# Attention and binary convolution on one core: half of the layer norm moved into the image loop, and the context product in float32

### What does this kernel compute?

```python
# x: (8, 64, 32, 32); HEADS 8, DIM_HEAD 32, N = 1024
mean, var = jnp.mean(x, 1, keepdims=True), jnp.var(x, 1, keepdims=True)
xn = (x - mean) / jnp.sqrt(var + EPS) * g + b
q, k, v = split(jnp.einsum('bchw,oc->bohw', xn, w_qkv))      # each (8, HEADS, 32, N)
q = q * scale
k = jax.nn.softmax(k, axis=-1)
context = jnp.einsum('bhcn,bhdn->bhcd', k, v)
out = jnp.einsum('bhcd,bhcn->bhdn', context, q)
x = jnp.einsum('bchw,oc->bohw', out, w_out) + b_out[None, :, None, None] + xn

y = conv3x3(jnp.sign(x), jnp.sign(W))                        # 64 -> 64 channels, padding 1
mean, var = jnp.mean(y, (0, 2, 3)), jnp.var(y, (0, 2, 3))
return (y - mean) * gamma / jnp.sqrt(var + BN_EPS) + beta + x
```

### Which lines change?

Only units 0 to 3 (pairs 0 and 1) are normalised before the loop; units 4 to 7 are centred, normalised, split and transposed inside it, one unit per image. The keys for the maximum use the high part of the input alone, with 64 contraction rows per image instead of the stacked 128; from pair 1 on both images of a pair are multiplied half an image at a time, and the two half maxima are joined. `XT` and the context are float32: eight matmuls with 64 output rows, even chunks into one half of the rows and odd chunks into the other, replace eight of 128 rows and eight residual ones, and `e_lo` is gone. `matrix` makes both images of a pair at once. The scaling of `R` moves from ScalarE to VectorE. Pairs 0 and 1 are convolved together, in four tiles, into whole images (pair 0 in the lower half of the partitions, pair 1 in the upper), pairs 2 and 3 one after the other into half-image rows; the stores of pairs 0 and 1 are 256 KB each. The high part of the first two units is made by VectorE, and the constant rows of `S` and `XT` are written by GpSimd once, ahead of use.

```diff
-        x_hi = sb("x_hi", [P, 2, N], bf16)
-        XT = sb("XT", [P, B, CH, 2, C], bf16)
-        e_lo = sb("e_lo", [P, 2, CH, HID], bf16)
+        x_hi = sb("x_hi", [P, PAIRS, N], bf16)
+        XT = sb("XT", [P, B, CH, C])
...
-        k_ps = [banks(0), banks(2)]
+        k_ps = ps[:, 0:2, :]
...
# VectorE, in the loop
-                    row_max(b + 1, 0)
-                    row_max(b + 1, 1)
-                    split_lo(b - 1, 1)
-                split_lo(b, 0)
+            def half_max(q, h, t):
+                dve.wait_ge(k_ready, 4 * q + 2 * h + t + 1)
+                nc.vector.tensor_reduce(mxp[:, h, :, t], k_ps, AX.X, ALU.max).then_inc(max_ready, 1)
...
+            half_max(2, 0, 0)
+            scale_r(0)
+            normalise(6)
+            half_max(2, 0, 1)
+            keep_xt(5)
+            split_lo(6)
...
+            add_input(3, 1, 2)
+            for j in range(B):
+                statistics(j)
...
# TensorE
+            def half_keys(q, h, t):
+                if h == 0 and t == 0:
+                    pe.wait_ge(row_ready, 2 * q)
+                else:
+                    pe.wait_ge(max_ready, 4 * q + 2 * h + t)
+                if t == 0:
+                    wait_hi(pe, 2 * q + h)
+                for d in two:
+                    last = nc.tensor.matmul(k_ps[:, d, :], wk_hi[d * C:d * C + C, t * P:(t + 1) * P],
+                                            x_hi[d * C:d * C + C, q, h * BANK:(h + 1) * BANK], start=True, stop=True)
+                last.then_inc(k_ready, 1)
...
                 for k in range(CH):
-                    nc.tensor.matmul(d_ps, XT[:, b, k].rearrange("p d c -> p (d c)"),
-                                     E[:, b % 2, k, :].bitcast(bf16)[:, 1::2], start=(k == 0), stop=False)
-                for h in two:
-                    pe.wait_ge(elo_ready, 2 * b + h + 1)
-                    for k in range(h * CPB, (h + 1) * CPB):
-                        d = k % 2
-                        last = nc.tensor.matmul(d_ps[d * C:d * C + C, :], XT[:, b, k, 0, :], e_lo[:, b % 2, k, :],
-                                                start=False, stop=(k >= CH - 2))
+                    d = k % 2
+                    last = nc.tensor.matmul(d_ps[d * C:d * C + C, :], XT[:, b, k, :], E[:, b % 2, k, :],
+                                            start=(k < 2), stop=(k >= CH - 2))
                 last.then_inc(d_done, 1)
...
-                for d in two:
-                    for t in range(NT):
-                        last = nc.tensor.matmul(m_ps[:, d * C:(d + 1) * C], wq[:, d, t, :], R[:, t, d, :],
-                                                start=(t == 0), stop=(t == NT - 1))
+                for t in range(NT):
+                    last = nc.tensor.matmul(m_ps, wq[:, t, :], R[:, t].rearrange("p d c -> p (d c)"),
+                                            start=(t == 0), stop=(t == NT - 1))
...
+                for k in range(first, end):
+                    for h in range(HALVES):
+                        for d in two:
+                            for q in two:
+                                last = nc.tensor.matmul(ps[q * C:(q + 1) * C, 2 * d + h, :], *taps(q, h, d, k),
+                                                        start=(k == 0), stop=(k == TAPS - 1))
...
             for b in range(B):
+                pair = b // 2 + 1
                 keys_t(b, 0)
+                if b == 0:
+                    first_keys(1, 0)
+                elif b == 1:
+                    half_keys(1, 0, 1)
+                elif pair < PAIRS:
+                    half_keys(pair, b % 2, 0)
+                if b < AHEAD:
+                    variance(b + AHEAD)
                 keys_t(b, 1)
...
+                if 1 <= b <= AHEAD:
+                    transpose_x(b + AHEAD - 1)
+                if b in (5, 7):
+                    apply_matrix(b // 2 - 2)
                 keys_t(b, 3)
...
+                if b + 1 < AHEAD:
+                    center(b + AHEAD + 1)
...
+                if b % 2 and b < LAST:
+                    pair_rows(pair)
+                if b > 1:
+                    context(b - 1)
+                if b % 2 and b >= 3:
+                    matrix(b // 2 - 1)
+            convolve_first(0, 2)
             project(LAST - 1)
-            matrix(2)
             context(LAST)
             apply_matrix(2)
-            pe.wait_ge(exp_ready, B * GROUPS)
+            convolve_first(2, 4)
             project(LAST)
-            convolve(0)
+            convolve_first(4, 6)
             matrix(3)
-            convolve(1)
+            convolve_first(6, 9)
             apply_matrix(3)
             convolve(2)
             convolve(3)
```

More of the change, by code:

```diff
@@ L205, in _ @@
-            sp.wait_ge(stored, 16 * HALVES * B)
+            for j in range(B):
+                by_pool = j in POOL_PARTS
+                sp.wait_ge(o_pool if by_pool else o_dve, sum((m in POOL_PARTS) == by_pool for m in range(j + 1)))
+                if j in (1, 3):
+                    for q in two:
+                        sp.dma_start(out_d[2 * q + j // 2], OUT[q * C:(q + 1) * C, j - 1:j + 1, :]
+                                     ).then_inc(stored, 16)
+                if j >= 4:
+                    for h in range(HALVES):
+                        sp.dma_start(out_d[j, :, h * BANK:(h + 1) * BANK], OUT[h * C:(h + 1) * C, j, :]
+                                     ).then_inc(stored, 16)
@@ L212, in _, with constant_rows @@
                                     pattern=[[-1, P]], channel_multiplier=1).then_inc(ident_ready, 1)
-            nc.gpsimd.memset(SG[:, :, 0:H + 2:H + 1, :], 0.0).then_inc(sg_zeroed, 1)
-            pool.wait_ge(sg_zeroed, 1)
-            nc.gpsimd.memset(SG[:, :, :, 0:W + 2:W + 1], 0.0).then_inc(sg_zeroed, 1)
+            def constant_rows(first, end, done):
+                for d in two:
+                    for row, value in ((d * C, MINUS_ONES), (C - d * C, 0.0)):
+                        if done:
+                            pool.wait_ge(s_const, done)
+                        nc.gpsimd.memset(S[row:row + 1, 2 * first + d:2 * end:2, :].bitcast(f32), value
+                                         ).then_inc(s_const, 1)
+                        done += 1
             def split_hi(n):
@@ L236, in _ @@
[L236 to L246, removed]
+                nc.gpsimd.tensor_copy(x_hi[:, q, part], XN[:, q, part]).then_inc(hi_ready, 1)
@@ new lines, in _ @@
+            constant_rows(0, 1, 0)
+            nc.gpsimd.memset(XT[:, :, :, 0:1], -1.0).then_inc(xt_const, 1)
+            pool.wait_ge(wkh_ready, 1)
+            for s in two:
+                nc.gpsimd.tensor_copy(wk_max[:, s, :], wk_hi[:]).then_inc(wkm_ready, 1)
+            split_hi(2)
+            split_hi(3)
+            constant_rows(1, PAIRS, 4)
+            split_hi(4)
+            nc.gpsimd.memset(SG[:, :, 0:H + 2:H + 1, :], 0.0).then_inc(sg_zeroed, 1)
+            pool.wait_ge(sg_zeroed, 1)
@@ L270, in keep_xt, with row @@
                 act.wait_ge(xt_done, n + 1)
[L271 to L278, removed]
+                src = xt_ps(n).rearrange("p (k d c) -> p k d c", d=2, c=C)
+                for d in two:
+                    last = nc.scalar.copy(XT[:, 2 * q + d, h * CPB:(h + 1) * CPB, 1:C], src[:, :, d, 1:C])
+                last.then_inc(xt_act, 1)
+            def row(b, done):
+                d = b % 2
+                act.wait_ge(row_done, done)
+                act.wait_ge(wkm_ready, d + 1)
+                nc.scalar.copy(wk_max[d * C:d * C + 1, d, :], ps[d * C:d * C + 1, 0, 0:HID]).then_inc(row_ready, 1)
             act.wait_ge(dve_const, 1)
@@ L282, in _, with query_value_weights @@
             square(1)
[L283 to L289, removed]
-                        nc.scalar.copy(wq[:, d].rearrange("p t s -> p (t s)"), w_ps[:, 0:HID]).then_inc(wqv_ready, 1)
-                    nc.scalar.copy(wv[:].rearrange("p t s -> p (t s)"), w_ps[:, HID:2 * HID]).then_inc(wqv_ready, 1)
-                if n - 2 in XT_BY_ACT:
-                    keep_xt(n - 2)
-            row(0)
+            log_var(0)
+            inverse_std(0)
+            log_var(1)
+            inverse_std(1)
+            square(2)
+            square(3)
+            act.wait_ge(qvraw_done, 1)
+            nc.scalar.copy(w_t[:, HID:3 * HID], o_ps[0:C, :]).then_inc(wtqv_ready, 1)
+            log_var(2)
+            inverse_std(2)
+            log_var(3)
+            inverse_std(3)
+            row(0, 1)
+            square(4)
+            keep_xt(0)
+            def query_value_weights():
+                act.wait_ge(wqv_done, 1)
+                nc.scalar.copy(wqv[:].rearrange("p a t s -> p (a t s)"), o_ps).then_inc(wqv_ready, 1)
             def out_weights():
@@ L502, in reciprocal_z, with first_max @@
-            def reciprocal_z(b):
+                src = xt_ps(n).rearrange("p (k d c) -> p k d c", d=2, c=C)
+                for d in two:
```

(222 more changed lines are left out.)

508 lines of the change are left out of this document (211 added, 297 removed).

### What does the profiler show before the change?

How to read it: one execution, slowest core, us unless ns; L and a number is a source line. 1 busy time by engine, 2 the same in 40 slices (tenths; PEclk the granted TensorE clock), 3 DMA queues, 4 the chain that set the end, 5 groups by cost and what they waited for, 6 DMA issues and landing times.

```text
span 116.1 us, 2129 instructions
## 1 busy us (share of the span) xinstructions
PE 88.2 (76%) x790; PEld 54.3 (47%) x790; DVE 74.8 (64%) x130; ACT 60.7 (52%) x117; POOL 14.6 (13%) x26
## 2 busy tenths in 40 slices
PE   5999998957299959999999998997799992400000
PEld 5745643523056536666585666555556441400000
DVE  4526549569775879689949996766642459267500
ACT  3044989896115675585656766384345140189100
POOL 6000348444300000000000000000000000005400
PEclk9999999999855999999999999999999999555555
DMA  3699025444440300000000000007156352007886
GB/s 82 190 326 307 10 63 121 90 90 93 94 90 10 81 3 6 0 0 0 0 6 0 0 0 6 0 0 158 23 134 153 86 117 64 0 0 172 207 205 140
DMA packets 5596, 9.07 MB, mean 78 GB/s; under 512 B 1684, under 2 KB 1748, under 8 KB 5588
## 3 DMA queue, kind: packets, MB, share of 16 engines
q1 hardware_dynamic: 4724, 8.69, 30.3%
q10 hardware_dynamic: 864, 0.26, 0.9%
HBM read 2.66 MB, written 2.10 MB: 41 GB/s over the span
## 4 chain that ended last, share of the span: by engine, by line
PE 64%; DVE 13%; ACT 12%; issue 4%; ACTq 1%
PE ps L629 8%; PE ps L642 7%; PE ps L607 7%; PE ps L630 6%; PE ps L579 4%; DVE ST L527 4%; ACT OUT L378 4%; PE ps L586 4%; PE ps L648 4%; PE ps L768 4%; PE ps L669 3%; PE ps L755 3%; PE ps L703 3%; PE ps L660 3%; PE ps L596 2%
## 5 line engine op out<-in xcount | busy, mean ns | idle before, releaser
L311 ACT ACTIVATE E<-ps 128x512 f32<-128x512 f32 x32 | 18.2, 596 | 9.5 <-PE ps L630 9.5
L499 DVE TENSOR_TENSOR e_lo<-E 128x1024 bf16<-128x1024 f32 x16 | 19.3, 1215 | 2.5 <-ACT E L311 2.2
L474 DVE TENSOR_REDUCE mx<-ps 128x1 bf16<-128x1024 f32 x16 | 18.9, 1218 | 1.6 <-PE ps L607 1.6
L629 PE MATMUL ps<-wk_max,S 128*128 128x256 bf16 x64 | 16.4, 288 | 1.5 <-ACT wk_max L277 1.2
L630 PE MATMUL ps<-wk_lo,S 128*128 128x256 bf16 x64 | 16.3, 287 | 0.0
L607 PE MATMUL ps<-S,wk_hi 128*128 128x512 bf16 x32 | 10.2, 410 | 1.7 <-DVE XN L452 1.7
L246 POOL TENSOR_TENSOR OUT<-OUT,X 128x512 f32<-128x512 f32 x2 | 2.8, 1400 | 66.4 <-ACT OUT L378 66.4
L226 POOL TENSOR_SCALAR x_hi<-XN,cst 128x512 bf16<-128x512 f32 x8 | 8.8, 1095 | 18.7 <-DVE XN L452 18.7
L642 PE MATMUL ps<-E,XT 128*128 128x256 bf16 x64 | 8.6, 276 | 0.8 <-issue 0.8
L452 DVE TENSOR_TENSOR XN<-ps,rstd 128x512 f32<-128x512 f32 x8 | 5.5, 688 | 5.6 <-ACT rstd L266 5.5
L629 PEld LDWEIGHTS ps<-wk_max,S 128*128 128x128 bf16 x64 | 6.5, 102 | 5.4 <-ACT wk_max L277 1.4
(11 more groups left out here) (111 smaller groups left out, 136.3 us busy)
## 6 DMA issues: line engine op xcount, KB each, us to landing
X<-X SPq DMA_DIRECT2D x16, 128.0 KB, 2.3
out<-OUT SPq DMA_DIRECT2D x16, 128.0 KB, 2.4
X<-in_x SPq DMA_DIRECT2D x3, 512.0 KB, 4.6
S<-x_hi SPq DMA_DIRECT2D x8, 128.0 KB, 2.3
S<-x_lo SPq DMA_DIRECT2D x8, 128.0 KB, 2.3
X<-in_x SPq DMA_DIRECT2D x2, 256.0 KB, 3.7
wc_in<-in_L_conv_W SPq DMA_DIRECT2D x1, 288.0 KB, 7.2
w_in<-in_L_conv_w_qkv ACTq DMA_DIRECT2D x1, 192.0 KB, 3.9
```

The costliest lines, as they stand in the source:

```text
L311: nc.scalar.activation(E[:, b % 2, 2 * g:2 * g + 2, :].rearrange("p k j -> p (k j)"), kt_ps[g % 2], ACT.Exp).then_inc(exp_ready, 1)
L474: nc.vector.tensor_reduce(mx[:, b % 2, t:t + 1], k_ps[t], AX.X, ALU.max).then_inc(max_ready[t], 1)
L499: nc.vector.tensor_tensor(e_lo[:, b % 2, half, :].rearrange("p k j -> p (k j)"), e, e.bitcast(bf16)[:, 1::2], ALU.subtract).then_inc(elo_r ...
L629: nc.tensor.matmul(dst, chunk, wk_max[:, b % 2, :], start=True, stop=False)
```

### What were the times without the change?

| what | value |
|---|---|
| median of two runs | 118.15 us (117.53 to 118.76) |
| profiled execution, own time | 117.93 us |
| its span in the profile | 116.1 us |
| TensorE busy | 88.2 us (76% of the span) |
| VectorE busy | 74.8 us (64%) |
| of it, the residual `e_lo` (L499) | 19.3 us |
| of it, the maximum of the keys (L474) | 18.9 us, 16 of 1.218 us |
| ScalarE busy | 60.7 us (52%) |
| GpSimd busy | 14.6 us (13%) |

### Did it help?

New time over old: 0.918, so faster.

The changed kernel takes 108.47 us (median of 11 runs, 107.45 to 108.68) against 118.13 us of the kernel before (10 runs): a ratio of 0.918, with an interval of 0.915 to 0.922. Its profiled execution has a span of 106.8 us, against 116.1 us. Where some executions of a kernel ran over 1.5% longer than its fastest, at a lower granted clock, ratios and intervals leave them out.

What follows compares the result with a forecast made beforehand. The prediction took TensorE to bound the loop. From 118.2 us it subtracted 6.5 for the earlier convolution end and 1.5 for earlier statistics: about 110 us, range 104.5 to 115.5, with 0.87 for faster by over 2%.

Steps and rivals of the forecast that it cites:

- The start of the loop near 18 us: Ahead of the loop: starting after four normalised units instead of eight moves the start from 35.10 to near 18 us, about 17 us earlier.
- TensorE's work falls to 80 to 83 us: Whole kernel: cheaper key and matrix products, less the dearer context, bring TensorE's 88.2 us of work to 80 to 83.
- the keys for the maximum: Key products on TensorE: 10.2 us before, expected to take 4 to 5 in 64-row halves run two at a time.
- The wider matrix product: Product of the 64x64 matrices on TensorE, both images of a pair at once: saves about 2 us.
- TensorE idles 8 to 11 us: Before the convolution's end: TensorE's idle time goes from some 9 us to 8 to 11, with more in-order waits in the loop.
- end near 90 us: End of the convolution: moves from near 96 us to near 90.
- The float32 context: Context in the loop: 1.72 us an image if column halves overlap, against 1.01 + 0.56; up to 3 us more in all.
- the residuals lie off the path: VectorE in the loop: its 19.3 us of residuals go, but lie off the path while TensorE is full.
- the feared 3.4 us an image: Context without overlapping column halves: 13.8 us more in all, ending near 124 us; slower was given 0.05.
- the statistics could start 1 to 2 us sooner: After the convolution: the statistics, 4.89 us for eight, can start before the last pair, gaining 1 to 2 us.
- The remaining tail stays: End of the kernel: apart from the earlier statistics, the rest of the tail was expected not to change.

### Why was the prediction right in its time and wrong in three of its terms?

The kernel went from 118.13 to 108.47 us; 110 us was predicted, 104.5 to 115.5.

**The main cause is the norm of the last four units inside the loop.** Putting those four units back ahead of the loop, with everything else as changed, took 112.99 to 113.65 us, a ratio of 0.962 (0.953 to 0.971) against 0.918: about 5 of the 9.7 us lost again. Ahead of the loop TensorE then idled 5.1 us instead of 2.4, with 1.6 and 1.3 us spent waiting for the first key maxima. Inside the loop the norm's chains on ScalarE and VectorE run beside key chunks and contexts, and the norm's matmuls fill TensorE where it would wait: with the norm ahead, and extra matmuls there that kept the clock at 1.00, the loop had 3.2 us of idle TensorE instead of 1.3. Half clock followed the idle time in the kernel before (0.58 from 30 to 35 us) and in the trace with the norm ahead, but it is not most of those 5 us: two executions with the norm ahead took 112.99 and 113.19 us at a mean granted clock of 0.928, where the changed kernel's executions had 0.925 to 0.941. The extra matmuls gave 114.25 us, no gain.

**The start of the loop near 18 us was right.** The first key chunk ran at 18.87 us instead of 35.10, and the loop became 11.2 us longer.

**"TensorE's work falls to 80 to 83 us" was wrong.** It was 86.7 us, from 88.2. Of the 2.1 us less up to the statistics all can be the clock: half clock from 32 to 38 us cost the kernel before an estimated 2.6 us of busy time (four of the keys for the maximum took 1.82 us where full clock takes 0.86, eight transposes 0.85 instead of 0.45, twelve key-chunk products 2.58 instead of 1.3). The mis-sized term was the keys for the maximum, forecast 5 to 6 us cheaper. Their 10.2 us of busy time held 32 records of 0.41 us, 13.1 us in sum, so the records overlap, and some ran at half clock. In the chain of waits two such matmuls took 0.43 us at full clock before, some 6.9 us for all; after, two 64-row halves take 0.32 us, and two that follow each other on the same rows, in the first pair, 0.53 us, some 6.0 us for all. With the halves replaced by full-height matmuls the kernel took 108.44 us, no difference that the runs show. The wider matrix product saved 1.2 us by its rows (four of 0.64 us, from two of 0.84 and two of 1.03), not about 2. The Trainium skill, page "TensorEngine Tiling (Array Packing)", section "Key Properties", says that tiles work in parallel but that changing the tiling mode drains TensorE. The traces agree as far as they go: the two 64-row matmuls start together at 46.50 us, and the matmul behind them starts 0.32 us later, though one 512-column stream at full clock takes about 0.21 us (half of the 0.43 us for two). That the drain is the difference is not shown.

**"TensorE idles 8 to 11 us" was wrong, and made up for it.** Up to the statistics the idle time fell from 9.6 to 3.7 us. The prediction took more calls in the loop for more in-order waits; here they were work to put between a request and its answer. Of the 8.0 us gained up to the statistics 5.9 are idle time and 2.1 busy time, where the prediction's sum took all of it from less work. The convolution did end near 90 us, at 89.3 instead of 96.0, but not for the reason given: that the total came out near is luck, as two errors of some 5 us each cancelled.

**The float32 context was sized right; that the residuals lie off the path did not hold in the new loop.** The context takes 1.88 us an image (1.72 estimated) instead of 1.57, 2.5 us more in all (up to 3 predicted): the two column halves do overlap, so the feared 3.4 us an image did not come. The 19.3 us of residuals on VectorE were called off the path. With the bfloat16 context and its residuals put back the kernel took 108.98 us, a ratio of 0.926 (0.920 to 0.933) against 0.918 (0.915 to 0.922): 2.1 us less TensorE work in the loop, but 3.1 us more idle time, partly waits for maxima on the fuller VectorE. Alone this part of the change shows no gain that the runs can tell from none.

**That the statistics could start 1 to 2 us sooner was right.** From the last product of the 64x64 matrices they started after 2.7 us before and after 1.4 us now. With the first convolution no longer spread between the last contexts and projections, and the copy of its first tile behind the last signs again, the kernel took 110.52 us, 2.0 us more. This includes fillers that the prediction did not count.

**"The remaining tail stays" was 1.2 us off**: from the end of the statistics the kernel before took 17.0 us, the changed one 15.8. The norm (about 5 us) and the tail of the convolution (about 2) make some 7 of the 9.7 us; the rest, which holds this 1.2 us, was not isolated.

### What carries over to other kernels?

Ahead of a loop, look at how long the engine that bounds the loop stands idle, and move into the loop the preparation that the first iterations don't need: here three centrings and four variances took 7.4 us of TensorE time in the loop (1.05 us each), and the move still gained about 5 us. Size a saving in matmuls by the spacing in the chain of waits, not by a line's busy time, whose records overlap. Before less work is counted as a gain, check that it is on the bounding engine, and how far the next engine is: with half of the key chunks' products left out, 6.2 us less TensorE work gave 4.0 us in the loop.

### What did the runs show of the hardware that was not expected?

- Float32 matmuls with 64 output columns of weights, into the two halves of the output partitions in turn, overlap: eight of 256 columns took 1.88 us, though one by one they would take an estimated 3.4 us at the rate of the centring (512 columns in 0.86 us).
- In the trace with the norm of the last four units ahead of the loop, TensorE was busy for 3.04 of 6.00 us, and its granted clock then was 0.50 for 9 us and 0.62 for the next 10, though it was busy for 8.55 of 9.00 us and 9.23 of 10.00 us there. Not every execution of that kernel does this: the traced one had a mean granted clock of 0.863, three others 0.901 to 0.928.
